# The expert stage as one block: rows carry their base and token number, and results are scattered to the output

## What was changed

The two blocks become one. Logits are computed token-major, with the transposed tokens as the stationary operand and the 8 router columns moving, so they need no transposition back. `xln` and its PSUM banks are double-buffered. ScalarE, not VectorE, scales the tokens. What is sent to a row is 513 words: scaled token, `x_sb` plus the shared result, and token number. The rows in DRAM are filled during the second attention, with a token number out of range. The loop over the 39 tiles computes gate and up of tile j+1 before down of tile j-1, transposes rows three ahead, has two buffers of `rT` and six of loaded rows, adds the base to the result, and scatters it to the output by token number. Loops of that stage are unrolled, but for TensorE's shared expert.

```diff
-                    sp.dma_start(dst.rearrange("(n p) d -> p n d", p=P), zeros[:, :].unsqueeze(1).broadcast_to([P, n, D])).then_inc(s["z_in"], 16)
+        def clear_rows(sp, n):     # in the second attention, beside the loads of context
+            sp.dma_start(shared["rows_in"][bass.ds(n * P, P), :], shared["blank"][:, :]).then_inc(shared["rows_clear"], 16)
...
-                    for k in range(KD):
-                        mm = pe.matmul(b_l[0:E1, :], router[:, k, :], xT[:, k, bass.ds(GTOK * g, GTOK)], start=(k == 0), stop=(k == KD - 1))
-                def transpose_logits(g):
-                    for i in range(GT):
-                        mm = pe.transpose(b_l[:, i * P:(i + 1) * P], lT[:, i * P:(i + 1) * P], ident[:, :])
+                for t in range(GT * g, GT * (g + 1)):
+                    for k in range(KD):
+                        mm = pe.matmul(logit[:, t, :], xT[:, k, t * P:(t + 1) * P], router[:, k, :], start=(k == 0), stop=(k == KD - 1))
...
-                            dve.tensor_scalar(routed[:, t, :], x_sb[:, t, :], mv[:, t, 0:1], score[:, bass.ds(t, 1)], ALU.subtract, ALU.mult)
+                    act.activation(sent[:, t % SENT, 0:D], x_sb[:, t, :], ACT.Identity, bias=shift[:, t:t + 1], scale=score[:, t:t + 1])
...
+            def add_shared(g):
+                if g >= QUADS:
+                    dve.wait_ge(gone[g % QUADS], 16 * GT * (g // QUADS))
+                for i in range(2):
+                    have(dve, s["down_done"], 2 * g + i + 1)
+                    at = (g % QUADS) * GT + 2 * i
+                    dve.tensor_tensor(sent[:, at:at + 2, D:2 * D], b_down[i][:, :].rearrange("p (t d) -> p t d", d=D), x_sb[:, GT * g + 2 * i:GT * g + 2 * i + 2, :], ALU.add)
...
+            for t in range(T):     # GpSimd
+                pool.wait_ge(s["scored"], t + 1)
+                pool.wait_ge(s["res_done"], t // 2 + 1)
+                if t % GT == 0 and t >= SENT:
+                    number_rows(t // GT)
+                pool.indirect_dma_start(rows_in, bass.IndirectOffsetOnAxis(ap=dest[:, t:t + 1], axis=0), sent[:, t % SENT, :], None)
+            all_sent(pool)
+            for j in range(FIRST_LOADS):
+                load_rows(pool, j)
...
             # TensorE, one step of the loop over expert tiles
-                if real(j - 1):
-                    down(j - 1, 1 - slot, experts % E1)
-                if real(j + 1):
-                    gate_up(j + 1, 1 - slot, experts // E1)
-                if real(j):
-                    transpose_hidden(j)
-                if real(j + 2):
-                    transpose_rows(j + 2, slot)
+                if real(j + 1):
+                    gate_up_rows(j + 1, experts // E1)
+                if real(j - 1):
+                    down_rows(j - 1, experts % E1)
+                if real(j + 3):
+                    transpose_rows(j + 3)
+                if real(j):
+                    transpose_hidden(j)
...
-                    act.copy(y[:, 1 - slot, :], b_y[1 - slot][:, 0:D])
+                    dve.tensor_tensor(y[:, i, :], b_y[(j - 1) % 2][:, 0:D], row_in[:, (j - 1) % ROWS, D:2 * D], ALU.add)
...
-            for t in range(T):
-                pool.indirect_dma_start(routed[:, t, :], None, rows_out, bass.IndirectOffsetOnAxis(ap=dest[:, t:t + 1], axis=0))
+                pool.indirect_dma_start(out_rows, rows_of(j), y[:, j % KEPT, :], None, bounds_check=last_row, oob_is_err=False)
```

More of the change, by code:

```diff
@@ L1089, in _ @@
                 pool.memset(ctx_z[:, :, :, :, :].bitcast(U32), 0).then_inc(s["zeroed"], 1)
+                pool.memset(shared["blank"][:, 0:2 * D].bitcast(U32), 0)
+                pool.memset(shared["blank"][:, 2 * D:ROW].bitcast(U32), T * P).then_inc(s["blanked"], 1)
+                pool.wait_ge(s["blanked"], 1)
                 pool.wait_ge(shared["attention1_in"], 16 * 4)
@@ L1163, in _ @@
                 sp.dma_start(dn[:, :, k, :], io["L1_ffn_down_w"][:, k * P:(k + 1) * P, :].rearrange("e p d -> p e d")).then_inc(shared["experts1_in"], 16)
+            for n in range(NE - T + 2):
+                clear_rows(sp, n)
             if T > 2:
                 with sp.Fori(1, T // 2) as u:
-                    load_context(sp, 2 * u, 0)
-                    load_context(sp, 2 * u + 1, 1)
+                    for i in range(2):
+                        load_context(sp, 2 * u + i, i)
+                        clear_rows(sp, NE - T + 2 * u + i)
         @block.tensor
@@ L1468, in experts1 @@
     NE = expert_tiles(T)
[L1469 to L1473, removed]
+    rows_in = shared["rows_in"]
+    out_rows = io["out"].rearrange("b s d -> (b s) d")
+    TOP, CHOSEN, SCORED = 1, 5, 9
     DEST = SCORED + 1 + 2 * int(np.ceil(np.log2(T))) + 4 + 2 * int(np.log2(E1)) + 8
     ROUTE = DEST + 7
+    QUADS = 2
+    SENT = QUADS * GT
+    ROWS, KEPT = 6, 4
     with ExitStack() as stack:
         mem = Memory(nc, stack)
-        sb, sem = mem.sb, mem.sem
-        routed = sb("d_routed", [P, T, D])
+        sb, ps, sem = mem.sb, mem.ps, mem.sem
         w_gu, w_dn = expert_weights(shared["next"])
@@ L1835, in experts1 @@
-        s = {n: sem("de_" + n) for n in names}
-        r_in = [sem(f"de_r_in{i}") for i in range(2)]
-        y_out = [sem(f"de_y_out{i}") for i in range(2)]
-        y_in = [sem(f"de_y_in{g}") for g in range(G)]
+        sent = sb("d_sent", [P, SENT, ROW])
+        ring = sb("d_ring", [P, ROWS * ROW])
+        xln = ring[:, 0:2 * GT * D].rearrange("p (i d) -> p i d", d=D)
+        row_in = ring[:, :].rearrange("p (i d) -> p i d", d=ROW)
+        token_no = sb("d_token_no", [P, T], U32)
+        xT = sb("d_xT", [P, KD, T * P])
@@ new lines, in experts1 @@
+        router = sb("d_router", [P, KD, E1])
+        s_raw = sb("d_s_raw", [P, KD + 1, 2 * F1])
+        s_w = [sb(f"d_s_w{i}", [P, KD + 1, 2 * F1], F32R) for i in range(2)]
+        s_gu = [w[:, 0:KD, :].rearrange("p k (n f) -> p k n f", n=2) for w in s_w]
+        s_dn = [w[:, KD, :].rearrange("p (k d) -> p k d", k=KF) for w in s_w]
+        before_me = sb("d_before", [P, P])
+        ones = sb("d_ones", [P, P])
+        rank8 = sb("d_rank8", [P, E1])
+        tile_no = sb("d_tile_no", [P, NE])
@@ new lines, in experts1 @@
+        lnv = sb("d_lnv", [P, T])
+        top = sb("d_top", [P, T])
+        score = sb("d_score", [P, T])
+        shift = sb("d_shift", [P, T])
+        first = sb("d_first", [P, T])
+        pick = sb("d_pick", [P, T, E1])
+        chosen = sb("d_chosen", [P, T, E1])
+        runs = [sb(f"d_run{i}", [P, T, E1]) for i in range(2)]
+        tiles = [sb(f"d_tiles{i}", [P, E1]) for i in range(3)]
+        start = sb("d_start", [P, E1])
+        past = sb("d_past", [P, NE, E1])
+        row = sb("d_row", [P, T])
@@ new lines, in experts1 @@
+        number = sb("d_number", [P, NE])
+        packed = sb("d_packed", [P, NE + 2])
+        sg = sb("d_sg", [P, 2, GTOK])
+        hid = sb("d_hid", [P, KF, GTOK])
+        xg = [sb(f"d_xg{i}", [P, KD, GTOK], F32R) for i in range(2)]
+        hg = [sb(f"d_hg{i}", [P, KF, GTOK], F32R) for i in range(2)]
+        rT = sb("d_rT", [P, 2, KD, P])
+        esg = sb("d_esg", [P, F1])
+        ehid = sb("d_ehid", [P, F1])
+        hT = sb("d_hT", [P, KF, P])
+        y = sb("d_y", [P, KEPT, D])
+        b_x = [ps(f"d_b_x{k}") for k in range(2 * KD)]
@@ new lines, in experts1 @@
+        b_gate, b_up = b_x[0:KF], b_x[KF:2 * KF]
+        b_down = [ps(f"d_b_down{i}") for i in range(2)]
+        b_l, b_c = ps("d_b_l"), ps("d_b_c")
+        b_r, b_h, b_gu, b_y = b_l, b_c, b_x[0:2], b_x[2:4]
+        logit = b_l[:, 0:T * E1].rearrange("p (t e) -> p t e", e=E1)
+        names = ("ident_ok", "router_in", "c_in", "id_in", "s_in", "ones_set", "rstd_done", "xln_done", "xT_done", "xT_used", "l_done",
+                 "route", "score_done", "scored", "numbered", "w_high", "w_split", "xg_high", "xg_split", "h_high", "h_split", "count_done",
+                 "gate_done", "up_done", "silu_done", "h_done", "down_done", "res_done")
@@ L1839, in experts1 @@
+        s = {n: sem("d_" + n) for n in names}
+        gone = [sem(f"d_gone{i}") for i in range(QUADS)]
+        names = ("rT_done", "rT_used", "gu_done", "silu_done", "h_done", "hT_done", "hT_used", "y_done", "y_used")
+        e = {n: sem("de_" + n) for n in names}
+        r_in = [sem(f"de_r_in{i}") for i in range(ROWS)]
+        FIRST_LOADS = 3
+        first_in = [sem(f"de_first_in{i}") for i in range(FIRST_LOADS)]
+        y_out = [sem(f"de_y_out{i}") for i in range(KEPT)]
         block = stack.enter_context(nc.Block())
-        LOADS = [(NE + 1 - i) // 2 for i in range(2)]
@@ L1842, in real, with load_rows @@
         def real(j):
-            return not isinstance(j, int) or 0 <= j < NE
-        def steps(eng, body):
-            first, last = 4, (NE - 3) // 2 * 2
-            for j in range(-1, first):
-                body(j, j % 2)
-            with eng.Fori(first // 2, last // 2) as u:
-                body(2 * u, 0)
-                body(2 * u + 1, 1)
```

(321 more changed lines are left out.)

363 lines of the change are left out of this document (18 added, 345 removed).

## What the kernel has to compute

```python
x = hidden_states.reshape(-1, Dm)          # layer-normed tokens
logits = x @ router_w                       # 256 x 8
expert_idx = jnp.argmax(logits, axis=-1)
score = jax.nn.sigmoid(jnp.max(logits, axis=-1))
xs = x * score[:, None]
for e in range(n_experts):
    m = (expert_idx == e)[:, None]
    xe = jnp.where(m, xs, 0.0)
    h = jax.nn.silu(xe @ gate_w[e]) * (xe @ up_w[e])
    out = out + jnp.where(m, h @ down_w[e], 0.0)
shared = jax.nn.silu(x @ shared_gate_w) * (x @ shared_up_w) @ shared_down_w
return (out + shared).reshape(S, B, Dm)     # added to the residual x
```

## Baseline

| what | value |
|---|---|
| measured time, median of 3 | 1999.38 us |
| span of the profiled execution | 1996.9 us |
| TensorE matmul busy | 1730.3 us (87%) |
| VectorE busy | 1347.3 us (67%) |
| ScalarE busy | 1178.8 us (59%) |
| GpSimd busy | 913.8 us (46%) |
| first instruction on TensorE in the expert stage | at 1667.5 us |
| TensorE's last instruction of the first block ends | at 1790.4 us |

### Profiler output for the unedited kernel

One profiled execution on the slowest core, in us unless ns is written; L12 is line 12 of the kernel. 1 busy time (PEld: TensorE's weight loads), 2 busy tenths in 40 slices (PEclk: granted clock), 3 DMA queues, 4 the chain that ended last, 5 costly groups with the idle time before them and its releaser, 6 DMA issues. The chain is left out here.

```text
span 1996.9 us, 49472 instructions
## 1 busy us (share of the span) xinstructions
PE 1730.3 (87%) x17248; PEld 1428.5 (72%) x17249; DVE 1347.3 (67%) x3073; ACT 1178.8 (59%) x2181; POOL 913.8 (46%) x870
## 2 busy tenths in 40 slices
PE   4788888878999995899999999999999996888880
PEld 3666666655888885788888888888888883674540
DVE  5999999956344445688787888778787873752222
ACT  3777777743232223688888888888888873322220
POOL 2677767723000001566666666666666650251116
PEclk8899999978999998899999999999999998999995
DMA  5000000013000002200000000000000003022215
GB/s 155 7 6 5 5 7 5 3 48 126 1 0 0 0 0 74 70 10 4 8 8 8 8 8 8 8 8 5 7 8 8 9 5 120 21 71 64 71 61 171
DMA packets 62571, 60.31 MB, mean 30 GB/s; under 512 B 11088, under 2 KB 58320, under 8 KB 61872
## 3 DMA queue, kind: packets, MB, share of 16 engines
q1 hardware_dynamic: 57568, 46.03, 7.5%
q0 software_dynamic: 4944, 13.51, 2.0%
HBM read 40.90 MB, written 18.61 MB: 30 GB/s over the span
## 5 line engine op out<-in xcount | busy, mean ns | idle before, releaser
L1417 POOL TENSOR_TENSOR c_qk_p<-c_qk,c_zero 128x512 f16<-128x512 f32 x128 | 133.1, 1040 | 269.9 <-PE c_b_t L1203 146.3
L1298 ACT COPY c_qkT<-c_b_t 128x1024 f16<-128x1024 f16 x256 | 255.6, 999 | 0.0
L1347 DVE TENSOR_REDUCE c_ssq<-c_sq 128x4 f32<-128x512 f32 x256 | 173.5, 684 | 86.0 <-ACT c_sq L1281 82.4
L1241 PEld LDWEIGHTS c_b_out<-c_wm,c_pc 128*128 128x128 f32 x1536 | 198.0, 188 | 19.5 <-DVE c_pc L1376 5.8
L1241 PE MATMUL c_b_out<-c_wm,c_pc 128*128 128x256 f32 x1536 | 203.7, 282 | 5.1 <-DVE c_pc L1376 3.3
L1190 PE MATMUL c_b_q<-c_wq,c_xT 128*128 128x512 f32 x768 | 202.3, 400 | 0.0
L1354 DVE SCALAR_TENSOR_TENSOR c_qk<-c_b_k,c_inv,c_gain 128x128 f32<-128x128 f32 x512 | 144.1, 344 | 83.1 <-ACT c_inv L1288 83.1
L1190 PEld LDWEIGHTS c_b_q<-c_wq,c_xT 128*128 128x128 f32 x768 | 147.3, 192 | 34.8
L1232 PE MATMUL c_b_pc<-c_probT,c_ctx_z 128*128 128x128 f32 x1024 | 147.7, 288 | 9.1 <-issue 5.1
L841 ACT ACTIVATE b_sg<-b_gate 128x512 f32<-128x512 f32 x64 | 38.3, 598 | 192.0 <-PE b_gate L779 191.8
L1419 POOL TENSOR_TENSOR c_qk_p<-c_qk,c_qk_p 128x512 f16<-128x512 f32 x128 | 151.1, 1181 | 0.0
(11 more groups left out here) (288 smaller groups left out, 4509.8 us busy)
## 6 DMA issues: line engine op xcount, KB each, us to landing
d_row_in<-expert_rows_in SPq DMA_DIRECT2D x39, 128.0 KB, 2.0
expert_rows_out<-d_y POOLq DMA_DIRECT2D x39, 128.0 KB, 2.0
x_sb<-in_x SPq DMA_DIRECT2D x4, 1024.0 KB, 8.8
c_ctx_z<-in_ctx SPq DMA_DIRECT2D x64, 64.0 KB, 2.3
out<-x_sb SPq DMA_DIRECT2D x8, 512.0 KB, 3.2
expert_rows_in<-d_zeros SPq DMA_DIRECT2D x1, 2560.0 KB, 17.1
expert_rows_in<-d_zeros SPq DMA_DIRECT2D x1, 2432.0 KB, 10.7
a_ctx<-in_ctx SPq DMA_DIRECT2D x32, 64.0 KB, 1.8
```

The lines of the kernel that those rows point to most:

```text
L1241: mm = pe.matmul(b_out[:, 0:D], pc[a][:, h, :], wm[b][:, ch.c * CH + h, :], start=(ch.c == 0 and h == 0 and m == 0), stop=(ch.c == CHUNKS ...
L1298: act.copy(qkT[:, i, :, :, :].rearrange("p a h n -> p (a h n)"), b_t[i][:, :].bitcast(F16)).then_inc(s["t_used"], 1)
L1347: dve.tensor_reduce(ssq[:, i * CH:(i + 1) * CH], sq[:, i, :].rearrange("p (h d) -> p h d", d=HD1), AX.X, ALU.add).then_inc(s["ssq_done"], 1)
L1417: pool.tensor_tensor(high[:, 0], qk[:, 0, :], zero[:, :].broadcast_to([P, CH * HD1]), ALU.add).then_inc(s["q_high"], 1)
```

## A guess before measuring

It took the last 335 us to be set by the shared stage, an expert loop bound by TensorE's queue, and a tail without TensorE; -46 -20 -12 +6 = -72 us gave 1927 us, range 1908 to 1950.

## Timing with the edit

Run time went up by 4.6%.

The changed kernel takes 2090.97 us (median of 4 runs, 2090.02 to 2097.68) where the kernel before takes 1999.95 us (median of 4 runs, 1997.79 to 2001.02): the ratio is 1.0463, with a 95% interval of 1.0444 to 1.0481. It is slower by 91 us, where 72 us less was forecast. The profiled execution has a span of 2088.9 us against 1996.9 us, 92.0 us more.

What follows compares the result with a forecast made beforehand.

Steps and rivals of the forecast that it cites:

- new waits: Expert loop: with the register load, expected to give back part of the 0.65 us saved, so 3.25 us a tile, not 3.13.
- The loop's gain without stalls: Expert loop, 39 tiles: gate and up ahead of down hide ScalarE's copy; 3.78 to 3.25 us a tile, -20 us.
- the bubble: Expert loop: TensorE's wait before each down product for ScalarE's copy of the hidden rows, 0.65 us a tile.
- The way to slower: Expert loop: scatters and wider row loads hold tiles over 5.7 us, +75 us or more, about 2020 us; slower: 0.03.
- the forecast's own terms for the rest: Everything outside the loop: tail -46 us, front with VectorE's relief -12 us, later sending of the last rows +6 us.
- The tail: After the last down product: 53.6 us with 32 serial gathers shrinks to about 7 us, -46 us.
- The front: Logits and shared expert: earlier first transposes and new logits shape -7 us, VectorE no longer scaling tokens -5 us.
- The 3.38 us ahead of the shared expert's last down product: End of shared expert: this wait should go as VectorE no longer scales tokens; together -5 us.
- The handover from the shared expert to the first expert tile: Between shared expert and first row transposes: addition, issues, transfer and row load take near 10 us, before 3.5: +6 us.

## Review

### Why the prediction was wrong

The forecast was 1927 us, 72 us less than before; measured were 2090.97 us, 91 us more than the 1999.95 us of before.

- **The main cause, missed.** The loads of expert rows wait for a scatter that is too recent. In 17 of the 39 tiles TensorE stood for 6.3 us, 107.7 us in all, until a scatter to the output had landed and the load held behind it had landed too. With the lower clock behind each stall the loop took 277.3 us instead of 150.2 us, +127.1 us, where -20 us had been forecast. The code asks for four tiles' distance where the ring has room for six, because the scatters count on four semaphores and the one of j mod 4 is picked where that of tile j-6 is meant. The prediction has no term for a load that waits for a scatter: what "new waits" and a register load would give back was put at 0.12 us a tile (3.25 instead of 3.13), without working out which scatter a load waits for, and the stalls made 2.8 us a tile (107.7 / 39). The trace shows this path and its length, and 17 is also the number of tiles for which the code names the scatter four back; how much of the time comes back with that index alone put right is not shown, for no such kernel was run.
- **The loop's gain without stalls: right in mechanism, too small in size.** Gate and up ahead of down was to hide ScalarE's copy of the hidden rows, and 3.25 us a tile was forecast. Tiles that don't stall take 3.02 us against 3.78 us. In these tiles nothing of the bubble came back: its 0.65 us (0.50 us of idle in the row; the forecast counted from the moment the transposes before it are issued) is gone, and 0.1 us more, as the down product itself takes 1.03 us instead of 1.13. The stalls hid this gain.
- **The way to slower: it happened, but for another reason, and with too low a chance.** It was said that the tail's gain would be eaten if a tile came to over 5.7 us through scatters and wider loads, with about 2020 us and a chance of 0.03. By the forecast's own terms for the rest (-46 -12 +6 us) about 5.1 us a tile would have been enough. The loop came to 7.1 us a tile (277.3 / 39). But the DMA engines were busy for 0.14 of the loop against 0.21 before, so it was a chain of two latencies, 2.4 us for the scatter and 2.66 us for the load, and not a rate.
- **The tail: right in mechanism, a little too large.** -46 us was forecast for the 32 gathers; the stretch behind the last down product fell from 51.5 us to 10.4 us, -41.1 us. About 2 us of the difference is that the forecast began at the last but one product (1943.3 us; the last ends at 1945.35). The rest is that 10.4 us remain where about 7 were forecast: 3.3 us to the landing of the last scatter at 2081.8, and 7.1 us behind it that no record explains.
- **The front, that is the logits and the shared expert: -12 us forecast, about -5 us measured.** Up to the first shared product the stage takes 43.6 us (1658.85 to 1702.45) against 45.4 us, and the shared expert 79.5 us (to 1782.00) against 83.0 us (1707.40 to 1790.37). The first transposes no longer wait for the tile numbers, but TensorE then worked at 1.2 GHz for 40 us, and a group of logits with its transposes, now 24 products and transposes in the records instead of 16, took 5.02 us and not less than 4.24 us. The 3.38 us ahead of the shared expert's last down product, which were to go as VectorE no longer scales the tokens, stayed: they end on the same addition of the shared result as before.
- **The handover from the shared expert to the first expert tile: +6 us forecast, +14.4 us measured.** The forecast counted the addition, two to four issues, a transfer and a row load. The rows now carry the shared result, so they leave only after it is added. GpSimd was behind: six scatters were issued from 1781.54 us on, the last at 1788.06, while TensorE had ended at 1782.00. Then the last scatter took 4.96 us to land, and the first row loads, three issued by each of two engines at once and 256.5 KB each, took 5.05 us to the first landing that TensorE waited for, where the first of three from one engine, at 128 KB, had taken 2.12 us. From TensorE's end to the first gate and up product lie 19.2 us instead of 4.8 us.

The terms add up: -3.1 (stages ahead) -1.8 -3.4 +14.4 (front, shared expert, handover) +127.1 (loop) -41.1 (tail) = +92 us.

### What to carry to other kernels

For a ring of buffers that is refilled by one queue and emptied by another, write down which use each refill waits for, by number, for a few steps, and compare the distance with the time from use to use: here tile j waited for tile j-4 while TensorE needed tile j right behind the work of tile j-4, and a scatter and a load stood unhidden on the path, 6.3 us each time. If the ring's length and the number of its semaphores differ (six and four), index each by its own modulus. And price a recurring stall with the clock: 6.3 us of waiting cost about 9 us here, mostly since the first products behind it ran at half the clock (up to 3.7 us instead of 1.72 for four of them).

### What the runs showed of the hardware that was not expected

In the logits' stage of the kernel after, TensorE was busy by its records all the time, in weight loads and in matmuls, and the granted clock stayed at its lower level, 1.2 GHz. The windows of two stretches of the logits, the kernel after (columns: the stretch, its length, busy time of TensorE's matmuls and weight loads, VectorE, ScalarE, GpSimd, then the granted clock, DMA share and GB/s):

```profile
1665.00:1675.00 10.00, 10.00 (x50) 10.00 (x49) 3.37 (x10) 2.35 (x4) 0.38 (x2) 0.50 0.16 3
...
1685.00:1695.00 10.00, 10.00 (x50) 10.00 (x49) 3.14 (x5) 3.72 (x5) 0.00 (x0) 0.50 0.01 2
```

The same stretch before, with 512 moving columns for each logits product, had TensorE less busy and the clock at its upper level of 2.4 GHz:

```profile
1685.00:1695.00 10.00, 7.51 (x34) 3.32 (x35) 4.23 (x14) 3.85 (x8) 0.00 (x0) 1.00 0.00 0
```

So a clock of 1.2 GHz can go with an engine that is 100% busy in the profile. What TensorE did differs: after, transposes mixed with products that load 128 x 128 weights for 8 moving columns; before, transposes mixed with products of 512 columns. After, TensorE had been idle for 7.03 us when its transposes began at 1662.22, the clock stood at 0.50 from then to about 1705 us, and it was at 0.98 over the ten microseconds behind that, in the shared expert's products, which began at 1702.45. The Trainium skill, in "TensorE: Matmul & The Clock Gate", section "What's actually happening", says that the throttled clock is the default and that activity releases it. The two levels agree with this trace, in which some 40 us of busy records went by at the lower one. Why it stayed there is open; no run changed the products alone.
